# Perceiver cross-attention block: identity made on chip, nine constant columns loaded early, lead tiles first and normalised by VectorE

### Which function is being tuned?

```python
def layernorm(x, g, b):            # g, b: ln1_g, ln1_b
    mu = mean(x); var = mean((x - mu)**2)
    return (x - mu) * rsqrt(var + 1e-5) * g + b
Kn = layernorm(ctx); k = Kn @ wk   # 6272 x 1024, 16 heads of 64
kn = k / max(||k||, 1e-12)         # by head
out = (qn @ kn^T) @ v              # v = Kn @ wv
```

### What was edited?

The two lead tiles are the first transfer on SyncE's queue. The table of constants (128 x 200 with the identity, and nine columns) is cut: ScalarE's queue loads the nine columns ahead of wk, the remaining 72 columns come with the tail weights, and GpSimd makes the identity. The transfers of group 1 and wv wait until the lead tiles have landed. GpSimd makes the column fold_d and ScalarE makes `fold`. VectorE makes x_hat = (x - mean) / std of the lead tiles; TensorE transposes x_hat, ScalarE adds 1 as it takes the high part out of PSUM, VectorE takes the low part as (PSUM + 1) - high, and GpSimd makes z from x_hat. The copy ident_r goes from VectorE to GpSimd. TensorE does the first transpose between the two fold products, and the second one between the first keys' products. The products on zeros at the start are 9, not 8.

```diff
-WARM = 8
+WARM = 9
...
 @block.sync
-            sp.dma_start(cst_col[:, :], cols_consts).then_inc(in_small, 16)
             sp.dma_start(ctx_s[:, LEAD, 0:2, :], ctx_v[:, 0:2, :]).then_inc(ctx_in[LEAD], 16)
             sp.dma_start(ctx_s[:, 0, 1:GROUP, :], ctx_v[:, 2:1 + GROUP, :]).then_inc(ctx_in[0], 16)
+            sp.wait_ge(ctx_in[LEAD], 16)
             sp.dma_start(ctx_s[:, 1, :, :], ctx_v[:, 1 + GROUP:1 + 2 * GROUP, :]).then_inc(ctx_in[1], 16)
             sp.dma_start(wv_s[:, :], wv).then_inc(in_wv, 16)
...
+            sp.dma_start(cst[:, :], consts).then_inc(in_tail_w, 16)
...
 @block.gpsimd
+            nc.gpsimd.memset(ones_sq[:, :], 1.0).then_inc(eye_step, 1)
+            pool.wait_ge(eye_step, 1)
+            nc.gpsimd.affine_select(ident, ones_sq[:, :], [[-1, P]], ALU.is_equal, 0.0, base=0,
+                                    channel_multiplier=1).then_inc(eye_ready, 1)
...
-            first_z(LEAD, range(2), -1)
+            pool.wait_ge(in_small, 16)
+            nc.gpsimd.tensor_scalar(fold_d[:, :], col[:, 1:2], col[:, 0:1], 1.0 / D, ALU.subtract,
+                                    ALU.mult).then_inc(fold_d_ready, 1)
+            pool.wait_ge(eye_ready, 1)
+            nc.gpsimd.tensor_scalar(ident_r[:, :], ident, 1.0, 0.0, ALU.mult, ALU.add).then_inc(ident_ready, 1)
+            for j in range(2):
+                pool.wait_ge(x_hat_ready, j + 1)
+                nc.gpsimd.tensor_scalar(z[:, LEAD, j, :], x_hat[:, j, :], 1.0, 1.0, ALU.mult, ALU.add).then_inc(z_ready, 1)
...
 @block.scalar
+            act.dma_start(col[:, :], cols).then_inc(in_small, 16)
             for half in range(2):
                 c = slice(half * HALF, (half + 1) * HALF)
                 act.dma_start(wk_s[:, c], wk[:, c]).then_inc(in_wk[half], 16)
...
+            def lead_high(j, bank):
+                act.wait_ge(zT_ready, j + 1)
+                act.wait_ge(one_zero_ready, 1)
+                nc.scalar.activation(zT_hi[:, 2, j * P:(j + 1) * P], ps[:, bank, j * P:(j + 1) * P], ACT.Identity,
+                                     bias=one_zero[:, 0:1], scale=1.0).then_inc(hi_ready, 1)
+            act.wait_ge(in_small, 16)
+            act.wait_ge(eye_ready, 1)
+            act.wait_ge(fold_d_ready, 1)
+            nc.scalar.activation(fold[:, :], ident, ACT.Identity, bias=fold_d[:, :], scale=col[:, 0:1]).then_inc(fold_ready, 1)
             group_std(LEAD, -1, end=2)
             weight_high(0)
-            zT_high(2, 1, end=1)
+            lead_high(0, 6)
             group_std(0, 0, first=1)
             weight_high(1)
-            zT_high(2, 2, first=1, end=2, bank=7)
+            lead_high(1, 7)
...
 @block.vector
-            def lead_scalars():
+            def lead_hats():
                 dve.wait_ge(r_ready, 1)
-                nc.vector.tensor_tensor(ln_mr[:, LEAD, 0:2], mv[:, LEAD, 0:2, 0], ln_r[:, LEAD, 0:2],
-                                        ALU.mult).then_inc(mr_ready, 1)
-                dve.wait_ge(mr_ready, 1)
-                nc.vector.tensor_scalar(ln_c[:, LEAD, 0:2], ln_mr[:, LEAD, 0:2], -1.0, 1.0,
-                                        ALU.mult, ALU.add).then_inc(zc_ready, 1)
+                for j in range(2):
+                    nc.vector.tensor_scalar(x_hat[:, j, :], ctx_s[:, LEAD, j, :], mv[:, LEAD, j, 0:1], ln_r[:, LEAD, j:j + 1],
+                                            ALU.subtract, ALU.mult).then_inc(x_hat_ready, 1)
+            def lead_low(j, bank):
+                dve.wait_ge(hi_ready, j + 1)
+                c = slice(j * P, (j + 1) * P)
+                nc.vector.scalar_tensor_tensor(zT_lo[:, 2, c], ps[:, bank, c], 1.0, zT_hi[:, 2, c].bitcast(F32),
+                                               ALU.add, ALU.subtract).then_inc(lo_ready, 1)
...
-            dve.wait_ge(in_small, 16)
-            nc.vector.tensor_tensor(fold_d[:, 0:1], col[:, 1:2], col[:, 0:1], ALU.subtract).then_inc(fold_ready, 1)
-            dve.wait_ge(fold_ready, 1)
-            nc.vector.tensor_scalar(fold_d[:, 1:2], fold_d[:, 0:1], 1.0 / D, None, ALU.mult).then_inc(fold_ready, 1)
-            dve.wait_ge(fold_ready, 2)
-            nc.vector.tensor_scalar(fold[:, :], ident, col[:, 0:1], fold_d[:, 1:2], ALU.mult, ALU.add).then_inc(fold_ready, 1)
             dve.wait_ge(ctx_in[LEAD], 16)
             stats(LEAD, range(2))
             dve.wait_ge(bn_ready, 2)
             aggregate(LEAD, range(2))
-            nc.vector.tensor_copy(ident_r[:, :], ident).then_inc(ident_ready, 1)
             rstd(LEAD, -1, end=2)
-            lead_scalars()
+            lead_hats()
             dve.wait_ge(ctx_in[0], 16)
             stats(0, range(1, GROUP))
...
             weight_low(0)
+            lead_low(0, 6)
             rstd(0, 0, first=1)
-            zT_low(2, 1, end=1)
             weight_low(1)
-            zT_low(2, 2, first=1, end=2, bank=7)
+            lead_low(1, 7)
...
 @block.tensor
-            pe.wait_ge(fold_ready, 3)
-            for half in range(2):
-                pe.wait_ge(in_wk[half], 16)
-                mm(k_ps[1][:, half, :], fold[:, :], wk_s[:, half * HALF:(half + 1) * HALF], start=True,
-                   stop=True).then_inc(wkf_ready, 1)
-            transposes(LEAD, 1, end=1)
-            transposes(LEAD, 2, first=1, end=2, bank=7)
-            first_keys(0)
-            first_keys(1)
+            pe.wait_ge(fold_ready, 1)
+            pe.wait_ge(eye_ready, 1)
+            fold_keys(0)
+            lead_transpose(0, 6)
+            fold_keys(1)
+            first_high(0)
+            lead_transpose(1, 7)
+            first_rest(0)
+            first_high(1)
+            first_rest(1)
             keys(1, halves=(0,), set_no=2)
```

More of the change, by code:

```diff
@@ L58 @@
 RW = 1664
-C_ID, C_CAUSAL, C_HEAD, C_GRP = 0, 128, 192, 196
-CCW = 200
+C_CAUSAL, C_HEAD, C_GRP = 0, 64, 68
+CCW = 72
 SLOTS = 8
@@ L68, with build_kernel @@
 WHOLE_UNTIL = TILES - 4
-def build_kernel(nc, x, ctx_rows, wq, wk, wv, wo, w1, w2, wqT, wkT, wvT, woT, fc1, fc2, cols_consts, rows,
+def build_kernel(nc, x, ctx_rows, wq, wk, wv, wo, w1, w2, wqT, wkT, wvT, woT, fc1, fc2, cols, consts, rows,
                  chunk_select, bias_rows, out):
@@ L79, in sem @@
             return ctx.enter_context(nc.semaphore(name))
-        cst_col = sb("cst_col", [P, CCW + CW])
-        cst = cst_col[:, 0:CCW]
-        col = cst_col[:, CCW:CCW + CW]
+        cst = sb("cst", [P, CCW])
+        col = sb("col", [P, CW])
+        ones_sq = sb("ones_sq", [P, P])
+        ident_s = sb("ident", [P, P])
         row = sb("row", [P, RW])
@@ L96, in build_kernel @@
         fc2_q = sb("fc2_q", [P, MC, D], I32)
-        ident = cst[:, C_ID:C_ID + P]
+        ident = ident_s[:, :]
         ctx_s = sb("ctx_s", [P, RING + 1, GROUP, D])
@@ L102, in build_kernel @@
         one_zero = sb("one_zero", [P, 2])
+        x_hat = sb("x_hat", [P, 2, D])
         z_lo = sb("z_lo", [P, RING, GROUP, D], F32R)
@@ L119, in build_kernel @@
         kn_lo = sb("kn_lo", [P, KN, INNER], F32R)
-        fold_d = sb("fold_d", [P, 2])
+        fold_d = sb("fold_d", [P, 1])
         fold = sb("fold", [P, P])
@@ L220, in build_kernel @@
         g_added = sem("g_added")
+        fold_d_ready = sem("fold_d_ready")
         fold_ready = sem("fold_ready")
+        x_hat_ready = sem("x_hat_ready")
         wkf_ready = sem("wkf_ready")
@@ L250, in build_kernel @@
         one_zero_ready = sem("one_zero_ready")
+        eye_step = sem("eye_step")
+        eye_ready = sem("eye_ready")
         eps_ready = sem("eps_ready")
@@ L376, in first_z @@
             def first_z(slot, places, group):
-                pool.wait_ge(zc_ready, group + 2)
+                pool.wait_ge(zc_ready, group + 1)
                 for j in places:
@@ L387, in z_shift @@
                                         ALU.mult).then_inc(mr_ready, 1)
-                pool.wait_ge(mr_ready, group + 2)
+                pool.wait_ge(mr_ready, group + 1)
                 nc.gpsimd.tensor_tensor(ln_c[:, slot, first:GROUP], one_zero[:, 0:1].broadcast_to([P, GROUP - first]),
@@ L436, in weight_extra @@
                 elif j == 4:
-                    pool.wait_ge(in_small, 16)
+                    pool.wait_ge(in_tail_w, 16 * 8)
                     nc.gpsimd.memset(decay[:, 0:1], 1.0).then_inc(decay_step, 1)
@@ L524, in make_z @@
                 slot = group % RING
-                act.wait_ge(zc_ready, group + 2)
+                act.wait_ge(zc_ready, group + 1)
                 if group >= RING:
@@ L869, in _ @@
             dve.wait_ge(decay_ready, 1)
+            dve.wait_ge(in_tail_w, 16 * 8)
             dve.wait_ge(qkv_ps, 1)
@@ L928, in transposes_split, with lead_transpose, fold_keys, first_high @@
                 last.then_inc(zT_ready, 1)
[L930 to L934, removed]
+            def lead_transpose(j, bank):
+                pe.wait_ge(x_hat_ready, j + 1)
+                nc.tensor.transpose(ps[:, bank, j * P:(j + 1) * P], x_hat[:, j, :], ident).then_inc(zT_ready, 1)
+            def fold_keys(half):
```

(17 more changed lines are left out.)

### Where does the old version spend its time?

How to read it: one execution, slowest core, us unless ns; L and a number is a source line. 1 busy time by engine, 2 the same in 40 slices (tenths; PEclk the granted TensorE clock), 3 DMA queues, 4 the chain that set the end, 5 groups by cost and what they waited for, 6 DMA issues and landing times.

```text
span 185.1 us, 3032 instructions
## 1 busy us (share of the span) xinstructions
PE 178.3 (96%) x871; PEld 131.2 (71%) x871; DVE 161.5 (87%) x457; ACT 151.8 (82%) x394; POOL 142.7 (77%) x137
## 2 busy tenths in 40 slices
PE   7899999999999999999999999999999999999894
PEld 2365665678887788878888888888788787586543
DVE  2899999999999899999999999999999999533560
ACT  3456799998999999999999999999898898226241
POOL 1327179989979989999999999999979989791000
PEclk9999999999999999999999999999999999999999
DMA  5899302001002020010010200000000000000000
GB/s 175 287 312 372 109 2 60 0 0 57 0 4 58 2 57 1 0 60 0 12 45 0 60 4 0 0 0 0 0 4 2 2 0 0 0 4 0 0 4 7
DMA packets 5904, 7.85 MB, mean 42 GB/s; under 512 B 496, under 2 KB 3576, under 8 KB 5888
## 3 DMA queue, kind: packets, MB, share of 16 engines
q1 hardware_dynamic: 5520, 7.11, 12.3%
q10 hardware_dynamic: 368, 0.56, 0.9%
HBM read 7.63 MB, written 0.03 MB: 41 GB/s over the span
## 4 chain that ended last, share of the span: by engine, by line
PE 68%; DVE 14%; ACT 8%; POOL 5%; DMA 2%; issue 2%; SPq 0%; POOLq 0%; ACTq 0%; DVEq 0%
PE ps L956 9%; PE ps L995 9%; PE ps L957 9%; PE ps L958 9%; PE ps L987 9%; PE ps L986 8%; PE ps L927 3%; DVE kn L718 3%; DVE n L702 3%; ACT kn_hi L521 3%; POOL kn_lo L415 3%; ACT k_sq L536 2%; DMA ctx_s<-in_ctx 2%; PE ps L982 2%; POOL z_lo L398 1%
## 5 line engine op out<-in xcount | busy, mean ns | idle before, releaser
L415 POOL TENSOR_TENSOR kn_lo<-kn,kn_hi 128x1024 fp32r<-128x1024 f32 (+1 forms) x45 | 103.5, 2310 | 6.2 <-ACT kn_hi L521 6.0
L718 DVE SCALAR_TENSOR_TENSOR kn<-rinv,ps 128x512 f32<-128x512 f32 x98 | 66.3, 677 | 1.7
L702 DVE TENSOR_REDUCE n<-k_sq 128x8 f32<-128x512 f32 x98 | 62.7, 679 | 1.7 <-ACT k_sq L536 1.3
L536 ACT ACTIVATE k_sq<-ps 128x512 f32<-128x512 f32 x98 | 53.8, 597 | 2.2 <-PE ps L958 0.8
L521 ACT ACTIVATE kn_hi<-kn 128x512 fp32r<-128x512 f32 x86 | 54.1, 637 | 1.3 <-DVE kn L718 0.2
L956 PE MATMUL ps<-wk_lo,zT_hi 128*128 128x512 f32 x96 | 40.3, 420 | 0.2 <-DVE zT_lo L695 0.2
L958 PE MATMUL ps<-wk_hi,zT_hi 128*128 128x512 f32 x96 | 37.9, 395 | 0.0
L957 PE MATMUL ps<-wk_hi,zT_lo 128*128 128x512 f32 x96 | 37.9, 395 | 0.0
L986 PE MATMUL ps<-kn_hi,z_lo 128*128 128x512 f32 x86 | 35.7, 416 | 0.1
L987 PE MATMUL ps<-kn_hi,z_hi 128*128 128x512 f32 x86 | 33.9, 394 | 0.0
L995 PE MATMUL ps<-kn_lo,z_hi 128*128 128x512 f32 x86 | 27.2, 395 | 0.0
(11 more groups left out here) (162 smaller groups left out, 172.4 us busy)
## 6 DMA issues: line engine op xcount, KB each, us to landing
ctx_s<-in_ctx SPq DMA_DIRECT2D x11, 256.0 KB, 2.7
row<-in_rows SPq DMA_DIRECT2D x1, 832.0 KB, 6.2
wk_s<-in_wk ACTq DMA_DIRECT2D x2, 256.0 KB, 3.8
wv_s<-in_wv SPq DMA_DIRECT2D x1, 512.0 KB, 5.4
wq_s<-in_wq SPq DMA_DIRECT2D x1, 512.0 KB, 4.0
wo_s<-in_wo SPq DMA_DIRECT2D x1, 512.0 KB
w_s<-in_w SPq DMA_DIRECT2D x2, 256.0 KB, 4.0
fc_q<-in_fc SPq DMA_DIRECT2D x2, 256.0 KB, 4.4
```

Of the source, the lines that this page charges most:

```text
L415: nc.gpsimd.tensor_tensor(kn_lo[:, buf, at:INNER], kn[:, buf, at:INNER], kn_hi[:, buf, at:INNER].bitcast(F32), ALU.subtract).then_inc(kn_l ...
L536: nc.scalar.activation(k_sq[:, buf, half * HALF:(half + 1) * HALF], k_ps[buf][:, half, :], ACT.Square).then_inc(sq_ready, 1)
L702: nc.vector.tensor_reduce(n2[:, buf, half * HH:(half + 1) * HH], heads(k_sq[:, sq, :])[:, half * HH:(half + 1) * HH, :], AX_X, ALU.add).th ...
L718: nc.vector.scalar_tensor_tensor(heads(kn[:, buf, :])[:, h, :], rinv[:, buf, h].unsqueeze(2).broadcast_to([P, HH, XD]), 1.0 / TINY, k_ps[k ...
```

### How fast was the old version?

| | before |
|---|---|
| median of 3 runs | 187.26 us |
| the profiled execution | 187.18 us |
| its span | 185.1 us |
| TensorE matmul busy | 178.3 us, 96% |
| VectorE busy | 161.5 us, 87% |
| ScalarE busy | 151.8 us, 82% |
| GpSimd busy | 142.7 us, 77% |
| chain that ended last | PE 68%, DVE 14%, ACT 8%, POOL 5%, DMA 2%, issue 2% |

### What happened to the run time?

About level: a run takes 0.37% less time than it did.

The kernel after takes 186.71 us (median of 20 runs, 186.07 to 187.43), the kernel before 187.22 us (20 runs, 187.02 to 188.52). The medians are 0.5 us apart. The ratio is 0.9963 with a 95% interval of 0.995 to 0.9976: 0.7 us or 0.4% faster. It is close to the ratio of the means, 187.40 and 186.68 us, and three executions of the kernel before, 187.94 to 188.52 us, pull the first of them up. So the gain is 0.5 to 0.7 us.

What follows compares the result with a forecast made beforehand. TensorE's pace was taken to bound the kernel from 15 us to the end of the context loop, so only the head counts; its steps, limited to 0.7 to 0.8 us, gave 186.5 us from 187.26, range 185.7 to 187.3 us.

Steps and rivals of the forecast that it cites:

- A head shorter by x should shift everything behind it by about x.: Head to end: behind the head the kernel runs at TensorE's pace, so time saved in the head is kept.
- Perhaps as much again: about 0.8 us: Lead tiles' load: 0.42 us gained by issuing first, perhaps as much again without the 104 KB table ahead; about 0.8 us.
- wk itself lands no earlier ... this step gains some 0.7 us.: Low part of folded wk, at 7.52 us behind group 0's statistics on VectorE: starts some 0.7 us earlier.
- The load of group 1 waits for the lead tiles ... 0.8 us earlier at most.: Group 1: held load lands at 8.6 us, so VectorE's statistics of it, at 9.44, come at most 0.8 us earlier.
- the feared way to a slower kernel: Head: group 1 and wv land past 9.44 us, statistics and head sums wait, 187.6 us; slower by over 1%: 0.03.
- The first transpose starts 1.3 to 1.6 us earlier ... that does not all count.: Lead tiles: x_hat on VectorE, ready some 0.5 us after the reciprocal, starts the first transpose 1.3 to 1.6 us earlier.

### Why the prediction of 0.8 us was right, and which of its steps were not

The prediction was 186.5 us, 0.4% under before, with the gain made in the head and kept to the end. The kernel took 186.71 us instead of 187.22, ratio 0.9963 (0.995 to 0.9976), a gain of 0.5 to 0.7 us. That the number came near is in part luck, as two errors offset each other: the lead tiles came 1.9 us earlier where 0.8 us was forecast, and 1.2 us of it was lost on the way to the second low part of wk, most of it at a wait for TensorE's fold product (0.8 us) that was not forecast.

**Main cause of the outcome.** The order of the first transfers: the lead tiles go first, and group 1 and wv are held back until they have landed. The lead tiles land at 3.0 us instead of 4.95, with 2.2 us from issue to landing instead of 3.8. With the transfers of before put back and all of the new computing kept, the kernel takes 187.02 us beside 187.14 us of the kernel before (ratio 0.9992, 0.9984 to 1.0001): the gain is gone. With only the wait ahead of group 1 taken out, the lead tiles still land at 3.1 us, but the kernel takes 187.17 us (ratio 1.0, 0.999 to 1.0011): the gain is gone too. With the transfers of after and the old route of z on GpSimd it takes 186.70 us (ratio 0.9975, 0.9963 to 0.9987): most or all of the gain is there. So the lead tiles in front bring nothing without the wait. What the wait would bring with the lead tiles in their old place was not measured.

**"A head shorter by x should shift everything behind it by about x."** It held: 0.67 us at the statistics of group 1, 0.7 us in the span.

**"Perhaps as much again: about 0.8 us" for the lead tiles.** This term was mis-sized. They are read 1.9 us earlier: 0.4 us by the issue, as said, and 1.6 us by the shorter transfer, where 0.4 us had been put down. Beside them before were the table of 104 KB ahead on the same queue and 256 KB of wk from 0.75 us; after, 4.5 KB and wk only from 1.23 us.

**"wk itself lands no earlier ... this step gains some 0.7 us."** The size came out near, 0.53 us at the first low part of wk (7.52 to 6.99) and 0.67 us at the second (8.63 to 7.96), but the path was another, and here most of the 1.9 us is lost. wk lands not only no earlier but 0.8 us later, a term that the prediction put at nothing: its first half is there at 5.1 us instead of 4.3, because 4.5 KB are issued ahead of it and because its transfer takes 3.9 instead of 3.5 us. The first fold product starts at 5.23 us instead of 4.75, and VectorE waits 0.81 us for ScalarE's high part. That wait was not in the prediction, which kept VectorE's own queue as the limit. The rest, some 0.5 us, went on that queue: ScalarE makes `fold` ahead of the lead tiles' standard deviation, and x_hat is longer than the two scalar operations (0.60 against 0.37 us). The wait for the fold product can't be bought off by holding more: with group 0 held too, wk lands 0.8 us sooner, but the products on zeros keep TensorE until 5.35 us, group 0 lands at 7.11 us, and the kernel takes 187.09 us beside 187.45 us of the kernel before (ratio 0.9984, 0.9971 to 0.9998).

**"The load of group 1 waits for the lead tiles ... 0.8 us earlier at most."** This step failed. The number came out near (8.77 us, forecast 8.6), but not for that reason: VectorE reads group 1 right behind the low part of the second transpose, without a wait, 0.7 us after it has landed (issued at 3.05, 5.0 us to landing). So the feared way to a slower kernel, a group 1 that lands too late, did not come about either. The wait on SyncE's queue is no cap, and the gain needs it. Without it the kernel takes 187.17 us (ratio 1.0, 0.999 to 1.0011): group 1 and wv are then under way together with wk, whose second half takes 5.7 us to land instead of 4.2 and is there at 7.4 us. That this is what costs the gain rests on one trace, in which TensorE's first fold product was slow as well (1.96 us). The Trainium skill, page "DMA: Bandwidth & Descriptors", section "Issuing engines are not separate DMA queues", says that transfers started by the scalar, sync or gpsimd engine all run on the same 16 DMA engines and interleave. The trace agrees: with two more loads on SyncE's queue a load on ScalarE's took 1.5 us longer.

**"The first transpose starts 1.3 to 1.6 us earlier ... that does not all count."** It starts 1.1 us earlier (6.16 against 7.28) and counts for little: with z on GpSimd again the time is 186.70 us (ratio 0.9975 against 0.9963, intervals that overlap), which leaves it at most some 0.5 us. TensorE comes to the transpose only behind the fold product.

**Not foreseen: half of the executions bring 1.0 us, half 0.2 us.** TensorE works at half pace at first. The products on zeros, of 512 columns each, follow 0.43 us apart, 1.2 columns per ns, the level of 1.2 GHz; those of the keys, of 512 columns as well, 0.23 us apart, which is near the level of 2.4 GHz. The moment of the rise differs between executions of one kernel. In the kernel after the fold product takes 1.07 to 1.11 us (executions of 186.34 and 186.38 us) or 1.77 us in the chain (187.31 us), while wk's halves take the same time to land within 0.2 us. Without the products on zeros the fold product takes 2.05 us, and the five executions 188.28 to 188.78 us. The kernel before has the same scatter, its four fold products took 1.98 or 2.67 us, but in the first case 0.96 us lay between the end of the high part of wk and the start of its low part (6.56 to 7.52), in the second 0.18 us, and the times were 187.18 and 187.24 us. So the change spent the slack that hid the late rise. The Trainium skill, page "TensorE: Matmul & The Clock Gate", section on the clock gate ("Part 1"), says that the transition comes at another point from run to run, as the gate's window does not start with the kernel. The traces agree: the same products are at half pace for longer in one execution than in another.

That the ten runs of each group all differ by this is inferred from three traces of this kernel, two low and one high; the other runs left none.

### What carries over to other kernels?

The first microseconds are a shared budget of the DMA engines: put first what starts the longest chain, hold back what is needed later but no more than that (with group 0 held back too the kernel was 0.4 us slower), and look at both chains, since a chain shortened by 1.9 us may give back 1.2 us to the next one. A small load that the first work needs goes ahead of a large one on its queue: behind it the kernel took 187.36 us. Slack taken out of a head exposes what the slack hid; here it was the moment at which TensorE comes to full pace, so judge such a change by many executions and by the spread of their times, not by one profile.

### What did the runs show of the hardware?

- A load of 4.5 KB on ScalarE's queue landed 2.4 us after issue when it went first, and 3.9 us when 256 KB were ahead of it on the same queue.
- 128 KB landed in 2.2 us as the first load, with 4.5 KB beside it and larger loads issued only 0.4 us later, and in 3.8 us as the second, with a 104 KB load ahead on its queue and 256 KB on another queue.
- The column of the granted clock does not show TensorE's start at half pace. It is full from the first stretch on, while the products follow 0.43 us apart. Stretch 0 to 5 us of the kernel after (busy us and counts of PE, PEld, DVE, ACT, POOL; then the granted clock, DMA share, GB/s), and two weight loads of its products on zeros:

```profile
0.00:5.00 5.00, 3.53 (x9) 1.14 (x9) 1.65 (x11) 2.16 (x4) 1.90 (x16) 1.00 0.60 175
```

```profile
3.44 0.15 PEld L1039 LDWEIGHTS ps<-zeros 128*128 128x128 bf16 x1 [0.28 <-issue]
...
3.87 0.15 PEld L1039 LDWEIGHTS ps<-zeros 128*128 128x128 bf16 x1 [0.28 <-issue]
```

- GpSimd makes the 128 x 128 identity in 0.20 + 0.29 us. ScalarE takes 0.49 us for `fold`, VectorE took 0.34 us.
